# A selective-scan block on one core: a product of dt and u moves from VectorE to GpSimd, and one diagonal is built a step later

### What does this kernel compute?

```python
x_conv = _silu(_causal_depthwise_conv(x_in, conv_w, conv_b))          # u
delta = jax.nn.softplus(dt_raw @ dt_proj_w.T + dt_proj_b)             # dt
def step(h, inp):
    dt_t, u_t, B_t, C_t = inp
    dA = jnp.exp(dt_t[:, :, None] * A[None])
    dBu = (dt_t * u_t)[:, :, None] * B_t[:, None, :]
    h = dA * h + dBu
    y_t = jnp.sum(h * C_t[:, None, :], axis=-1)
    return (h, y_t)
```

### Which lines change?

For the chunks 1 to 7, GpSimd multiplies dt and u of the first half in two instructions ahead of its product 12, as soon as dt is there; VectorE no longer does so at part 12.5. The third diagonal is built behind scan 14 (part 14.5) instead of scan 13. The waits of GpSimd's products 12 and 13 for VectorE's product and for the third diagonal are gone; that of product 14 for the subtraction and the fourth diagonal stays.

```diff
-DIAG_PART = (10.5, 10.5, 13.5, 14.5, 15.5, 15.5, STEPS + 3.5, STEPS + 5.5)
+DIAG_PART = (10.5, 10.5, 14.5, 14.5, 15.5, 15.5, STEPS + 3.5, STEPS + 5.5)
@@ vector_done (GpSimd)
                 if prepare:
-                    if k == 12:
-                        pool.wait_ge(s_du, 2 * (i + 1) + 1)
-                    if k == 13:
-                        pool.wait_ge(s_diag, PAIRS * (i + 1) + 3)
                     if k == 14:
                         pool.wait_ge(s_low, 2 * (i + 1) + 1)
                         pool.wait_ge(s_diag, PAIRS * (i + 1) + 4)
@@ turn (GpSimd)
+                    if prepare and k == 12:
+
+                        j = i + 1
+                        pool.wait_ge(s_dt, 2 * j + 1)
+                        for b in range(CH_B):
+                            t0 = slice(b * SEQ, (b + 1) * SEQ)
+                            last = pool.tensor_tensor(du[:, t0].rearrange("p (n q t) -> p q n t", n=BLK_B, q=2),
+                                                      dt[:, 0, t0].rearrange("p (q n t) -> p q n t", q=2, n=BLK_B),
+                                                      u[:, parity(j), 0, t0].rearrange("p (q n t) -> p q n t", q=2, n=BLK_B),
+                                                      ALU.mult)
+                        last.then_inc(s_du, 1)
                     if scan and not by_vector(i, k):
                         pool.wait_ge(s_scan, 2 * (i * STEPS + k + 1))
                         vector_done(i, k, prepare, finish, route)
@@ product (VectorE)
-                if known(2 * j + half, 1):
-                    return
@@ prepare_part (VectorE)
                 if k == 12.5:
                     softplus(j, 0)
-                    product(j, 0)
```

### Where does the old version spend its time?

How to read it: one execution, slowest core, us unless ns; L and a number is a source line. 1 busy time by engine, 2 the same in 40 slices (tenths; PEclk the granted TensorE clock), 3 DMA queues, 4 the chain that set the end, 5 groups by cost and what they waited for, 6 DMA issues and landing times.

```text
span 1021.9 us, 25089 instructions
## 1 busy us (share of the span) xinstructions
PE 742.4 (73%) x9094; PEld 633.2 (62%) x9124; DVE 907.9 (89%) x1380; ACT 672.1 (66%) x948; POOL 675.1 (66%) x291
## 2 busy tenths in 40 slices
PE   5378568777866787678767876877675741899995
PEld 2266456566656666566656565656564731899995
DVE  3799999999999999999999999999999944577774
ACT  7869577965887587768776877696654230445542
POOL 1177677666976696679667866886687353365765
PEclk9579879876988797879888987998797875899998
DMA  2401220141124115301521152114201836444542
GB/s 69 167 22 44 84 63 22 45 161 45 50 83 163 30 42 111 134 30 57 132 97 37 50 161 68 45 52 155 63 32 42 210 94 205 133 132 134 146 131 66
DMA packets 77438, 92.11 MB, mean 90 GB/s; under 512 B 8016, under 2 KB 62624, under 8 KB 77344
## 3 DMA queue, kind: packets, MB, share of 16 engines
q1 hardware_dynamic: 70944, 73.38, 24.6%
q0 software_dynamic: 6400, 17.34, 4.7%
HBM read 65.74 MB, written 20.76 MB: 85 GB/s over the span
## 4 chain that ended last, share of the span: by engine, by line
DVE 53%; PE 22%; issue 13%; POOL 4%; ACT 3%; DMA 3%; DVEq 1%; SPq 1%; POOLq 0%; ACTq 0%
DVE h L1150 40%; PE y L1528 6%; PE drive L1515 6%; PE y L1454 5%; DVE late_w L965 2%; POOL h L606 2%; POOL sorted_d L558 2%; DVE stat L954 2%; DVE e_dt L998 2%; DVE du_parts L1024 1%; DMA h<-mod_rows_d 1%; PE drive L1435 1%; DVE dt L1003 1%; PE side L1503 1%; ACT decay L678 1%
## 5 line engine op out<-in xcount | busy, mean ns | idle before, releaser
L606 POOL TENSOR_TENSOR h<-h,c_rep 128x2048 f32<-128x2048 f32 x125 | 510.7, 4086 | 237.7 <-DVE h L1150 70.1
L1150 DVE TENSOR_TENSOR_SCAN h<-decay,drive 128x512 f32<-128x512 f32 x512 | 580.4, 1198 | 7.6 <-PE drive L1435 4.8
L678 ACT ACTIVATE decay<-dt,a_neg 128x1024 f32<-128x1024 bf16 x254 | 276.8, 1144 | 72.7 <-DVE h L1150 72.6
L1454 PE MATMUL y<-ident_f,h 128*128 128x128 f32 x2048 | 309.9, 317 | 4.5 <-POOL h L606 2.6
L1454 PEld LDWEIGHTS y<-ident_f,h 128*128 128x128 f32 x2048 | 284.8, 166 | 14.9 <-issue 3.9
L1435 PE MATMUL drive<-late_w,duT 64*128 64x64 bf16 x4096 | 108.5, 201 | 150.1 <-DVE h L1150 143.6
L1435 PEld LDWEIGHTS drive<-late_w,duT 64*128 64x128 bf16 x4096 | 81.5, 101 | 189.4 <-DVE h L1150 154.3
L628 POOL DMA_INDIRECT out<-h2T,ids x72 | 86.7, 1204 | 65.3 <-DVE h2T L1250 48.8
L558 POOL DMA_INDIRECT sorted_d<-h,slot_i x64 | 67.8, 1059 | 36.5 <-DMA h<-mod_rows_d 13.6
L902 ACT ACTIVATE u<-drive 128x512 f32<-128x512 f32 x72 | 42.7, 593 | 63.5 <-PE drive L1515 62.7
L1515 PE MATMUL drive<-decay,c_rep 128*128 128x128 f32 x576 | 68.8, 279 | 0.7 <-ACT decay L893 0.7
(11 more groups left out here) (167 smaller groups left out, 882.6 us busy)
## 6 DMA issues: line engine op xcount, KB each, us to landing
c_rep<-c_rows_d SPq DMA_DIRECT2D x64, 512.0 KB, 7.8
decay<-sorted_d SPq DMA_DIRECT2D x72, 128.0 KB
decay<-sorted_d SPq DMA_DIRECT2D x72, 64.5 KB
x_sb<-x_in SPq DMA_DIRECT2D x9, 512.0 KB, 4.0
x<-x_in SPq DMA_DIRECT2D x8, 512.0 KB, 5.9
h<-x SPq DMA_DIRECT2D x8, 512.0 KB, 3.5
h<-mod_rows_d SPq DMA_DIRECT2D x16, 256.0 KB, 11.3
late_w<-w_fc_in SPq DMA_DIRECT2D x8, 256.0 KB, 5.5
```

What stands on the lines that cost most here:

```text
L606: pool.tensor_tensor(hk, hk, c_rep[:, pair, :, :], ALU.mult).then_inc(s_hc, 1)
L678: last = act.activation(decay[:, DECAY_SLOT[k], s, :], dt[:, half, :], ACT.Exp, scale=a_neg[:, half, 2 * pair + s:2 * pair + s + 1])
L1150: last = dve.tensor_tensor_scan(h[:, k % H_RING, s, t0], decay[:, DECAY_SLOT[k], s, t0], pairs[:, :, s], 0.0, ALU.mult, ALU.add)
L1454: last = pe.matmul(y[:, b, q * P:(q + 1) * P], h[:, k % H_RING, s, t0:t0 + P], ident_f[:, :], start=first and q == 0, stop=final and q == ...
```

### How long did it take before?

| | before |
|---|---|
| median of 3 runs | 1025.85 us (1024.09 to 1026.73) |
| profiled execution, its own time | 1023.68 us |
| span of that execution | 1021.9 us |
| VectorE (DVE) busy | 907.9 us, 89% |
| TensorE (PE) busy | 742.4 us, 73% |
| GpSimd (POOL) busy | 675.1 us, 66% |
| ScalarE (ACT) busy | 672.1 us, 66% |
| chain that ended last | DVE 53%, PE 22%, issue 13%, POOL 4% |

### What was expected?

VectorE was taken to bound the kernel where the change acts; about 1.5 us saved less some 1.1 us waiting nets 0.4 to 0.5 us a turn, times seven about 3.3 us, giving 1022.4 us, range 1016.0 to 1027.5 us.

### Faster or slower?

Change in run time: -0.26%.

The kernel takes 1023.34 us after the change (median of 20 runs, 1020.62 to 1025.93) against 1025.51 us before (20 runs, 1024.09 to 1027.59): the ratio is 0.9974, 95% interval 0.9967 to 0.998. That is a small gain, 0.26% by the ratio (the two medians alone are 2.2 us, 0.21%, apart), clear of noise. The profiled execution after took 1022.58 us, with a span of 1020.8 us.

A forecast was written before the change was run, and what follows sets the result against it.

The forecast's parts named there:

- The saving: VectorE, seven preparing turns: the pair of products (1.29 us) and a 0.22 us wait for dt go, about 1.5 us each.
- GpSimd's cost: GpSimd ahead of product 12: dt times u, 1024 elements at product 12's rate, an estimated 2.2 us.
- The strongest way to a slower kernel: GpSimd's strided bf16 operands run at half rate (4.4 us), the subtraction waits 3.3 us, kernel about 1038 us; slower: chance 0.17.
- The gate: VectorE's gate, which reads PSUM, keeps its 0.75 us beside GpSimd's new work.
- The held subtraction: VectorE's subtraction, reached at 410.9, waits some 1.1 us until GpSimd's products 12 and 13 end at about 412.0.
- The sum: Net gain over the seven preparing turns: 0.4 to 0.5 us in each, about 3.3 us together.
- The larger chance: Whole kernel: faster was given 0.53, within 0.3% 0.30, slower 0.17.

### Why was the prediction right in mechanism, and which of its terms were off?

**Main cause.** Taking the product of dt and u off VectorE, the bottleneck in these turns, saved 1.3 to 1.5 us in each of seven turns. On GpSimd the product stands ahead of the multiplications of the states by C behind scans 12 and 13. VectorE now reaches its subtraction behind scan 14 (the product minus its bf16 part) before the second of them is done, and was held until then, or came late by itself: 0.9 us a turn was lost. In the turn shown the subtraction was reached 0.21 us behind the end of that multiplication before, and 0.84 us ahead of it after. The kernel went from 1025.51 to 1023.34 us, ratio 0.9974 (0.9967 to 0.998). The proof is the pair of runs that moved the end of GpSimd's multiplication behind scan 13. With that multiplication cut to one of its two states, every subtraction took 1.20 us and the kernel took 1014.96 us beside 1023.50 before on the same chip. With dt times u made twice on GpSimd, the subtraction took up to 4.39 us and the kernel 1038.92 us (one run) on that chip.

**The saving, forecast at 1.5 us a turn: right in five turns, 0.2 us high in two.** In VectorE's timeline before, dt and the gate (the multiplication that writes `zs`) stand on either side of the product:

```profile
400.25 1.22 DVE L1003 SCALAR_TENSOR_TENSOR dt<-v_dt,e_dt 128x1024 bf16<-128x1024 bf16 x1
401.69 1.29 DVE L977 TENSOR_TENSOR l_dt<-dt,u 128x512 f32<-128x512 bf16 x2 [0.22 <-DVE dt L1003]
402.90 0.74 DVE L1054 TENSOR_TENSOR zs<-side,zs 128x512 bf16 x2
```

From the start of dt to the start of the gate VectorE took 402.90 - 400.25 = 2.65 us before, and takes 400.41 - 399.27 = 1.14 us after; 1.51 us went. In the first two of the seven turns VectorE had not waited 0.22 us for its own dt before (2.47 us from dt to the gate), so 1.33 us went there: 10.2 us in all instead of 10.5.

**GpSimd's cost, an estimated 2.2 us: right.** The two instructions take 2.27 us. The strongest way to a slower kernel, GpSimd at half the rate of its multiplications of the f32 states on the strided bf16 operands, did not come: 1024 elements in 2.27 us is 2.2 ns each, against 2.0 ns in those multiplications. The Trainium skill (GPSIMD Engine Reference, 4.1 Engine selection) puts elementwise work of two inputs on GpSimd at about twice VectorE's time; here it is 2.27 against 1.29 us, 1.8 times, so the trace about agrees.

**The gate, forecast to be untouched: right.** The gate took 0.75 us beside GpSimd's work, as before; one of its two inputs is in PSUM. The scans, with the drive in PSUM, kept their 1.2 us as well.

**The held subtraction, forecast at 1.1 us a turn: right in kind, somewhat high.** The seven subtractions took 13.76 us instead of 7 x 1.20 = 8.40, 0.77 us a turn. Another 0.99 us in two turns is scan 14's wait for its drive (0.15 and 0.84 us), which was not in the forecast: with no diagonal of B built on VectorE between scans 13 and 14, TensorE must make that drive sooner. This wait cost no more than the hold would have, since in either case the subtraction ended about 1.08 us behind GpSimd's multiplication (412.16 and 411.08; 608.84 and 607.75). Together 0.91 us a turn. The Trainium skill (SBUF — State Buffer, Who interferes with whom) states that a VectorE instruction with two SBUF inputs contends with a GpSimd instruction that reads SBUF, and that whichever starts first blocks the other for its whole length; the ends 1.07 to 1.09 us apart agree with a full block, not with a slowdown.

**The sum, forecast at 3.3 us: low for the turns, high for the kernel.** In the seven stretches from dt of the first half of the channels to dt of the second half, which hold all that the change touches, 230.65 us became 226.70: 3.95 us, 0.56 a turn instead of 0.4 to 0.5. The ratio leaves 0.26%, about 2.7 us, and the medians are 2.2 us apart. So 1.3 to 1.8 us of what the turns gained did not reach the kernel's time; the forecast had no term for it, and where it goes is not shown. Taking 3.3 us off the 1025.85 us known then gives 1022.55 us, while 1022.4 was forecast; 1023.34 us, 0.9 us above, lies in the forecast range. That nearness is in part luck, as the turns gained more than forecast and the rest of the kernel took more than that back. The larger chance was given to a gain of over 0.3%, and the gain stayed within 0.3%.

**Which half of the change did it.** Neither half gives the whole gain by itself. With the third diagonal of B built behind scan 14 and the product left on VectorE the ratio was 1.0019 (1.0009 to 1.0029). With the product moved and the diagonal left behind scan 13 it was 0.9991 (0.9981 to 1.0002): the diagonal, whose inputs are both in SBUF, then met GpSimd's multiplication behind scan 12 and took 2.05 us instead of 0.67. Moving the diagonal is what lets the moved product pay, since it leaves no VectorE operation with two SBUF inputs between scans 13 and 14.

**What stays open.** With the diagonal alone moved the kernel lost 1.9 us, of which the turns show 0.69; where the rest came from was not found. With GpSimd's multiplication behind scan 13 cut to half, the kernel took an estimated 5.8 us less than with the whole change (1014.96 us beside 1023.50 x 0.9974 = 1020.8), of which the turns show 3.7. From dt of the second half in the last turn to the end, the six profiled executions took between 291.5 and 294.1 us, a spread as wide as the gain; the profile after is 1.4 us longer there than the one before, and what sets this was not tested.

### What carries over to other kernels?

Work given to an engine that is idle a third of the time, as GpSimd here, isn't free when that engine shares something with the bottleneck: price it by what the bottleneck meets at the new end of the helper's queue. Write down, for each bottleneck operation with two SBUF inputs, when the helper's current operation will end; in this kernel an operation with one of its inputs in PSUM could stand where the collision would be. If one such operation is held for most of the gain, look at what the helper does just ahead of it: here a multiplication about 2 us shorter was worth 5.8 us of the kernel by estimate, 3.7 us of it seen in the turns.

### What did the runs show of the hardware?

A held VectorE instruction was not let in between two GpSimd instructions that follow each other at once. In the turn that prepares no chunk, one shift of the layer norm, 8 elements per partition, stood there for 7.66 us. Two such shifts together took 0.22 us in a turn where GpSimd was idle. VectorE, then GpSimd, in the trace after the change:

```profile
776.37 7.66 DVE L979 SCALAR_TENSOR_TENSOR shift<-mv,rstd 128x8 f32<-128x8 f32 x1
```

```profile
775.89 8.10 POOL L613 TENSOR_TENSOR h<-h,c_rep 128x2048 f32<-128x2048 f32 x2
```

It was reached 0.48 us into the first of the two products and ended at 784.03, with the second one (783.99). The same shift took 7.66 to 8.17 us in all six profiled executions, beside two multiplications back to back each time. The price of the hold was thus the whole run of back-to-back instructions on GpSimd, not the rest of one; it is one place in the program.
